# A four-layer Mamba stack with an FP4 feed-forward: input pass and feed-forward weights moved to the front of the scan block, turns written out

## The diff under test

The input pass has no block of its own any more. Its 16 chunks are loaded in five batches into tiles that the scan doesn't need yet, are normalised there and stored to xbuf; the first chunk is transposed from the tile itself. The feed-forward weights are quantised on VectorE in five pieces, transposed by TensorE into the PSUM tile bu, copied by ScalarE and stored to device memory in the same place; the third block loads them. All 64 turns are written out instead of looped. The rate A is multiplied by 1 - 3e-6, and the four taps of the convolution are added in the order 3, 2, 1, 0.

```diff
+EXP_CENTRE = -(1.0 - 3e-6)
-def normalise_input(nc, x, xbuf, CH, sem, x_stored):
...
+    BATCHES = [(0, 1), (1, 4)] + [(c, c + 4) for c in range(4, CH, 4)]
...
+        held = [tile[:].rearrange("p k t -> p (k t)").rearrange("p (c t d) -> p c t d", t=NT, d=D)
+                for tile in (h, hc, dA, durep[0], durep[1])]
...
+        piece = [flat_h[:, i * NT * D:(i + 1) * NT * D] for i in range(3)]
...
         def turns(eng, turn):
-            turn(0, 0)
-            turn(1, 1)
-            with eng.Fori(0, (TOT - 4) // 4) as i:
-                for r in range(2, 6):
-                    turn(4 * i + r, r % 4)
-            turn(TOT - 2, 2)
-            turn(TOT - 1, 3)
+            for g in range(TOT):
+                turn(g, g % 4)
...
# SyncE, ahead of the turns
+            load_raw(0)
             for src, dst in ((w["par"], par[:]), ...):
                 sp.dma_start(dst, src).then_inc(consts, 16)
-            load_x(0)
             load_inw(0, 0)
+            load_raw(1)
             load_mid(0)
+            load_raw(2)
             load_skip(0, 0)
+            load_raw(3)
+            load_raw(4)
+            store_normed(0)
+            store_normed(1)
+            sp.wait_ge(n0_stored[0], 16)
+            sp.wait_ge(n0_stored[1], 48)
             load_x(1)
+            for i in range(3):
+                load_piece(i)
+            store_normed(2)
             store_c(0, 0)
             for j in range(QS):
                 load_c(0, 0, j)
+            store_normed(3)
+            store_normed(4)
+            for i in range(3, PIECES):
+                load_piece(i)
             store_delta(0, 0)
...
+            sp.wait_ge(n0_stored[4], 64)
             load_du(0, 0, 0)
             load_x(2)
+            sp.wait_ge(piece_copied, PIECES)
+            sp.dma_start(wguT_dram, wguT).then_inc(weights_saved, 16)
+            sp.dma_start(wdT_dram[:, 0:GT - 1], wdT[:, 0:GT - 1]).then_inc(weights_saved, 16)
...
# TensorE
-                for k in range(4):
-                    ins = pe.matmul(W[b][:], taps[:, 4 * e + k, :], xs[:, e, k:k + T], start=k == 0, stop=k == 3)
+                for k in (3, 2, 1, 0):
+                    ins = pe.matmul(W[b][:], taps[:, 4 * e + k, :], xs[:, e, k:k + T], start=k == 3, stop=k == 0)
...
             for e in range(DB):
                 project_in(0, e, 1)
+            turn_piece(0)
             transpose_x(1)
+            turn_piece(1)
             for e in range(DB):
                 project_in(1, e, 0)
+            turn_piece(2)
             for e in range(3):
                 convolve(1, e)
             broadcast_b(group(0, 0), 0)
+            for i in range(3, PIECES):
+                turn_piece(i)
...
# GpSimd, ahead of the turns
+            pool.wait_ge(weights_saved, 48)
...
# VectorE
-                dve.scalar_tensor_tensor(a_log, a_exp, -1.0, a_k, ALU.mult, ALU.mult).then_inc(a_step, 1)
+                dve.scalar_tensor_tensor(a_log, a_exp, EXP_CENTRE, a_k, ALU.mult, ALU.mult).then_inc(a_step, 1)
...
+            n0_statistics(0)
+            n0_normalise(0)
             work_out_a()
+            n0_statistics(1)
+            for i in range(2, len(BATCHES)):
+                n0_statistics(i)
+                n0_normalise(i - 1)
+            n0_normalise(len(BATCHES) - 1)
+            for i in range(PIECES):
+                quantise_piece(i)
             times_b(group(0, 0), 0)
+            dve.wait_ge(piece_turned, PIECES)
+            dve.wait_ge(piece_copied, PIECES)
...
# third block: the weights arrive ready
-            for i in range(GP):
-                turn_wgu(i)
-            for i in range(DP):
...
-                turn_h(wdq[:]).then_inc(S["w_turned"], 1)
             turn_x(0, 0, 0, 0)
-            pe.wait_ge(S["wd_copied"], DP)
+            pe.wait_ge(S["wgu_loaded"], 16)
+            pe.wait_ge(S["wd_loaded"], 32)
```

More of the change, by code:

```diff
@@ L19 @@
 SIGMOID = "sigmoid_and_others"
+MAGIC = 1.5 * 2.0 ** 22
+EXP_CENTRE = -(1.0 - 3e-6)
 LN2 = 0.6931471805599453
@@ L116, in mamba_layers @@
-def mamba_layers(nc, xbuf, w, NL, L, sem, x_stored):
+def mamba_layers(nc, x, xbuf, wguT_dram, wdT_dram, w, NL, L, sem):
     TOK, D = xbuf.shape
@@ L129, in mamba_layers @@
     C_DB, C_CB = 0, DB
-    assert KD == 2 and DB == 4 and CS == 4 and TOT % 4 == 0 and TOT >= 12 and CH % 4 == 0 and CH >= 4
     xv = xbuf.rearrange("(c t p) d -> c p t d", t=NT, p=P)
+    raw = x.rearrange("(c t p) d -> c p t d", t=NT, p=P)
+    GP, IN = w["wgu"].shape[0] // NT, w["wd"].shape[1]
+    GT, PIECES = -(-IN // P), GP + w["wd"].shape[0] // P
+    assert KD == 2 and DB == 4 and CS == 4 and TOT % 4 == 0 and TOT >= 12 and CH == 16 and PIECES <= 5 and KD * GP * T <= 8 * T and GT * D <= DB * T
+    BATCHES = [(0, 1), (1, 4)] + [(c, c + 4) for c in range(4, CH, 4)]
     with ExitStack() as ctx:
@@ L172, in mamba_layers @@
         hc = sb("hc", [P, 8, T])
+        held = [tile[:].rearrange("p k t -> p (k t)").rearrange("p (c t d) -> p c t d", t=NT, d=D)
+                for tile in (h, hc, dA, durep[0], durep[1])]
+        flat_h, flat_hc = h[:].rearrange("p k t -> p (k t)"), hc[:].rearrange("p k t -> p (k t)")
+        piece = [flat_h[:, i * NT * D:(i + 1) * NT * D] for i in range(3)]
+        piece_ex = flat_h[:, 3 * NT * D:4 * NT * D]
+        wguT = flat_hc[:, 0:KD * GP * T].rearrange("p (k n) -> p k n", k=KD)
+        wdT = sz[:, 1].rearrange("p e t -> p (e t)")[:, 0:GT * D].rearrange("p (k d) -> p k d", k=GT)
+        fp_max, fp_scale, fp_nudged, fp_rec = (sb("fp_" + n, [P, NT * D // 16]) for n in ("max", "scale", "nudged", "rec"))
+        n0_st = sb("n0_stats", [P, 4 * NT, 6])
+        n0_diff, n0_tmp, n0_root = (sb("n0_" + n, [P, 4 * NT]) for n in ("diff", "tmp", "root"))
+        n0_mean, n0_ve, n0_ln, n0_guess = (sb("n0_" + n, [P, 2, 4 * NT]) for n in ("mean", "var", "ln", "guess"))
         carry = sb("carry", [P, NA])
@@ L205, in mamba_layers @@
                              "root_done", "normed", "weighted", "x_ready"))
-        set_up = sem("set_up")
+        set_up, x_stored = sem("set_up"), sem("x_stored")
+        n0_stored = [sem(f"n0_stored{i}") for i in range(len(BATCHES))]
+        piece_loaded = [sem(f"piece_loaded{i}") for i in range(PIECES)]
+        fp_step, piece_ready, piece_turned, piece_copied, weights_saved = (
+            sem(n) for n in ("fp_step", "piece_ready", "piece_turned", "piece_copied", "weights_saved"))
+        raw_loaded = [sem(f"raw_loaded{i}") for i in range(len(BATCHES))]
+        n0_stats, n0_means, n0_var, n0_ln_done, n0_guessed, n0_newton, n0_rooted, n0_normed = (
+            sem("n0_" + n) for n in ("stats_done", "means_done", "var_ready", "ln_done", "guess_ready", "newton", "root_ready",
+                                     "normed"))
         def by_layer(tile):
@@ L379, in load_res @@
                 c = ready(m % CH)
-                sp.wait_ge(x_stored, 16 * (CH + m))
+                if positive(m):
+                    sp.wait_ge(x_stored, 16 * m)
                 sp.dma_start(x_res[:], xv[c]).then_inc(res_loaded, 16)
@@ L387, in store_x, with load_raw, store_normed, load_piece @@
                 sp.dma_start(xv[c], x_res[:]).then_inc(x_stored, 16)
+            def load_raw(i):
+                for c in range(*BATCHES[i]):
+                    sp.dma_start(spot(c), raw[c]).then_inc(raw_loaded[i], 16)
+            def store_normed(i):
+                sp.wait_ge(n0_normed, i + 1)
+                for c in range(*BATCHES[i]):
+                    sp.dma_start(xv[c], spot(c)).then_inc(n0_stored[i], 16)
+            load_raw(0)
             for src, dst in ((w["par"], par[:]), (w["biases"], biases[:]), (w["spread_b"], spread_b[:]), (w["gather"], gather[:]), (w["ident"], ident[:])):
                 sp.dma_start(dst, src).then_inc(consts, 16)
-            load_x(0)
+            def load_piece(i):
+                if i >= 3:
+                    sp.wait_ge(piece_turned, i - 2)
+                if i < GP:
+                    sp.dma_start(piece[i % 3].rearrange("p (t d) -> p t d", t=NT),
+                                 w["wgu"][i * NT:(i + 1) * NT].rearrange("t p d -> p t d")).then_inc(piece_loaded[i], 16)
+                else:
+                    sp.dma_start(piece[i % 3][:, 0:IN], w["wd"][(i - GP) * P:(i - GP + 1) * P]).then_inc(piece_loaded[i], 16)
             load_inw(0, 0)
+            load_raw(1)
             load_mid(0)
+            load_raw(2)
             load_skip(0, 0)
+            load_raw(3)
[4 more added lines that the diff above has]
+            sp.wait_ge(n0_stored[1], 48)
             load_x(1)
+            for i in range(3):
+                load_piece(i)
+            store_normed(2)
             store_c(0, 0)
@@ L439, in _ @@
             store_x(TOT - 1)
-            sp.wait_ge(x_loaded, 16 * (TOT + 1))
-            sp.wait_ge(x_stored, 16 * (CH + TOT))
+            sp.wait_ge(x_loaded, 16 * TOT)
+            sp.wait_ge(x_stored, 16 * TOT)
         @block.tensor
@@ L478, in transpose_x @@
             def transpose_x(n):
```

(189 more changed lines are left out.)

50 lines of the change are left out of this document (23 added, 27 removed).

## The computation

```python
x = x + mamba_stack(_layernorm(x), ...)          # 4 layers
x = x + ffn(_layernorm(x), w_gate, w_up, w_down)

# one Mamba layer, D_INNER 512, D_STATE 16, 4 taps
xs, z = split(x @ in_w.T)
xc = silu(cb + sum(xp[:, k:k + L] * cw[:, k] for k in range(4)))
dt, B, C = split(xc @ xp_w.T)
delta = softplus(dt @ dt_w.T + dt_b)
A = -exp(A_log)
h = h * exp(delta_t * A) + (delta_t * u_t) * B_t   # for every token, (512, 16) states
y = sum_n(h * C_t) + xc * D_skip
x = layer_norm((y * silu(z)) @ out_w.T + x, w, b)

# feed-forward
h = silu(q(x) @ q(w_gate).T) * (q(x) @ q(w_up).T)
out = q(h) @ q(w_down).T                         # q: FP4 and back, blocks of 16
```

## Where the time went without the edit

| what | value |
| --- | --- |
| median of three runs | 8526.1 us |
| the profiled execution: its own time | 8524.19 us |
| the profiled execution: its span | 8522.4 us |
| VectorE busy | 7936.9 us (93%) |
| GpSimd busy | 6990.0 us (82%) |
| TensorE matmul busy | 6497.0 us (76%) |
| ScalarE busy | 5407.2 us (63%) |
| instructions in the span | 96647 |
| instruction queues | 3.29 MB and 3.93 MB |
| VectorE busy from 1000 to 7000 us | 5843.04 us |
| scans (4096 of 128x512) | 3769.8 + 1197.0 us |

### Its profile

The page is one execution under the profiler, slowest core; times in us unless marked ns, Lnnn a source line. Parts: engine busy times, 40 slices in busy tenths (PEclk is TensorE's granted clock), DMA queues, the critical chain, the costliest instruction groups (busy, mean ns, idle before and its releaser), DMA issues. The chain is left out here.

```text
span 8522.4 us, 96647 instructions
## 1 busy us (share of the span) xinstructions
PE 6497.0 (76%) x21028; PEld 2513.0 (29%) x21028; DVE 7936.9 (93%) x8028; ACT 5407.2 (63%) x8725; POOL 6990.0 (82%) x3390
## 2 busy tenths in 40 slices
PE   3778777777777777877778777777777777764888
PEld 1222222222222222222222222222222222221555
DVE  3999999999999999999999999999999999995777
ACT  2666666666676666667666666666666666752444
POOL 1888888888888898888888888988888888884555
PEclk9899998988998899889899898989898988986999
DMA  4455443445444544445444454544554444541110
GB/s 134 98 117 120 116 115 97 114 119 132 112 104 111 121 115 113 107 117 123 118 114 112 101 118 115 121 117 107 117 119 117 112 106 106 124 112 43 37 38 30
DMA packets 567641, 909.46 MB, mean 107 GB/s; under 512 B 58288, under 2 KB 202032, under 8 KB 565936
## 3 DMA queue, kind: packets, MB, share of 16 engines
q1 hardware_dynamic: 566960, 902.24, 44.1%
HBM read 715.36 MB, written 186.65 MB: 106 GB/s over the span
## 5 line engine op out<-in xcount | busy, mean ns | idle before, releaser
L832 POOL TENSOR_TENSOR hc<-h,crep 128x1024 f32<-128x1024 f32 x2048 | 4785.2, 2361 | 837.0 <-PE acc L473 755.7
L950 DVE TENSOR_TENSOR_SCAN h<-dA,carry,bu 128x512 f32<-128x512 f32 x3072 | 3769.8, 1266 | 94.3 <-issue 51.8
L935 DVE TENSOR_TENSOR bu<-durep,B_all 128x1024 f32<-128x1024 f32 x2048 | 2485.6, 1214 | 192.1 <-DMA durep<-du_dram 142.5
L603 ACT ACTIVATE dA<-drep,cur 128x512 f32<-128x512 f32 x4096 | 2618.7, 710 | 13.9 <-DMA drep<-delta_dram 13.8
L455 PE MATMUL B_all<-dtc,spread_b 128*128 128x512 f32 x2048 | 1352.2, 747 | 1646.5 <-DVE bu L935 1645.0
L612 ACT COPY carry<-h 128x4 f32<-128x4 f32 x1023 | 201.0, 197 | 2232.2 <-DVE h L950 2184.8
L473 PE MATMUL acc<-hc,gather 128*32 128x512 f32 x8192 | 1279.9, 701 | 4.4 <-POOL hc L832 4.4
L950 DVE TENSOR_TENSOR_SCAN h<-dA,bu 128x512 f32<-128x512 f32 x1024 | 1197.0, 1206 | 9.0 <-ACT dA L603 8.9
L493 PE MATMUL work<-xT,inw 128*128 128x512 f32 x2048 | 1020.2, 643 | 59.5 <-ACT xT L623 48.9
L455 PEld LDWEIGHTS B_all<-dtc,spread_b 128*128 128x128 f32 x2048 | 366.8, 212 | 2330.2 <-DVE bu L935 2266.2
L503 PE MATMUL work<-xs,taps 128*128 128x512 f32 x2048 | 965.2, 614 | 0.0
(11 more groups left out here) (166 smaller groups left out, 6683.6 us busy)
## 6 DMA issues: line engine op xcount, KB each, us to landing
drep<-delta_dram SPq DMA_DIRECT2D x1024, 256.0 KB, 6.0
durep<-du_dram SPq DMA_DIRECT2D x1024, 256.0 KB, 6.7
crep<-c_dram SPq DMA_DIRECT2D x1024, 64.0 KB, 6.4
delta_dram<-za SPq DMA_DIRECT2D x64, 1024.0 KB, 4.3
du_dram<-relu SPq DMA_DIRECT2D x64, 1024.0 KB, 5.3
x_in<-xbuf SPq DMA_DIRECT2D x65, 512.0 KB, 3.9
x_res<-xbuf SPq DMA_DIRECT2D x64, 512.0 KB, 3.9
xbuf<-x_res SPq DMA_DIRECT2D x64, 512.0 KB, 5.6
```

Source lines behind the costliest of these rows:

```text
L603: act.activation(dA[:, 4 * (s % 2) + k, :], drep[q % 2][:, k, :], ACT.Exp, scale=cur[:, p_, 4 * s + k:4 * s + k + 1]).then_inc(da_ready, 1)
L832: pool.tensor_tensor(hc[:, pair, :], h[:, pair, :], crep[:, j:j + 1, :].to_broadcast([P, 2, T]), ALU.mult).then_inc(hc_ready, 1)
L935: dve.tensor_tensor(bu[:, 2 * k:2 * k + 2, :], durep[q % 2][:, 2 * k:2 * k + 2, :], B_all[:].unsqueeze(1).to_broadcast([P, 2, T]), ALU.mul ...
L950: dve.tensor_tensor_scan(h[:, r, :], dA[:, r, :], bu[:, k, :], start, ALU.mult, ALU.add).then_inc(scanned, 1)
```

## Timing with the edit

Change in run time: -2.6%.

The changed kernel took 8302.39 us (median of four runs, 8300.88 to 8310.76), the kernel before 8525.23 us beside it: a ratio of 0.9743 with a 95% interval of 0.9728 to 0.9759. The profiled execution spans 8299.1 us against 8522.4 us, 223.3 us less. Four stretches make up that difference; their borders are the first product on VectorE, its first instruction in the last block (7786.06 us before) and its first statistics there.

The account below looks back on a forecast made before the run. Three limits: input pass and setup run serially, loop ends stall a scan with VectorE about 98% busy, and the last block first quantises weights. 8526.1 - 96 - 85 - 48 = 8297 us, range 8265 to 8345 us.

Parts of the forecast that it names:

- its three places: Start up to the scan's first product, 96 us saved; the scan's loop, 85 us; the last block's start, 48 us.
- Two terms: Front: 96 us saved by moving the input pass into the block; scan: 85 us saved by writing the turns out.
- 15 idle times of 6 to 7 us: Scan: VectorE's waits at 15 loop ends, eight put down to issue, about seven to late exponentials, some 95 us together.
- seven late exponentials: Scan: about seven of VectorE's 6 to 7 us waits, put down to a late ScalarE exponential, answer to loop ends.
- The mis-sized term: Scan: written-out turns never jump back; of some 95 us of waits, 85 us saved.
- the 10 us held back for stalls of straight-line code: Scan: 10 us of the some 95 us left for leftover stalls, giving 85 us saved.
- Instruction traffic: Written-out scan: traffic should hardly change, since 7.2 MB are already fetched for 96,647 instructions.
- The input pass and the front: Before the scan: first transposed chunk copied 99 us earlier, some 3 us given back, 96 us saved.
- The failed step: Front: other chunks, about 55 us, and five weight pieces, about 40 us, fit into VectorE's 101.69 us of idle time.
- the 118.7 us that the forecast implied: Front: the scan's first product, at 214.69 us before the change, with 96 us saved ahead of it.
- The weights out of the last block: Last block's start: ready weights leave one input load and one addition before the statistics, about 8.5 us; 48 us saved.
- The scale of the rate and the order of the taps: Rate A and convolution taps: they change no shape and no count, so no time.

## Review

### Why the total was right, and which terms were off

The forecast of 8297 us was 5.4 us under the measured 8302.4 us. Its direction and its three places were right, and so was the mechanism of two of them, the loop and the last block. In the front it left out what the neighbours of the moved work would do. Two terms were mis-sized in opposite directions, by 16 and 15 us, and that the total is closer than its terms is luck.

**The main cause: the returns of the loop.** The largest part of the 223 us saved is that the scan of 64 turns, written out, became 99.7 us shorter. The forecast put down 15 idle times of 6 to 7 us on VectorE, some 95 us, to the ends of the looped passes and expected 85 us back. With the loop of four turns put back alone, the kernel took 8399.7 us and the scan 101.7 us more; with a loop of eight turns (7 passes instead of 15) the scan took 44.8 us more. The traces show one idle time of 5.5 to 7.4 us on VectorE for each return to the loop's start: 14 in the kernel before (8 put down to "issue", 6 to a late exponential of ScalarE, 87.6 us together), 14 with the loop of four turns put back, 6 with the loop of eight. The forecast counted seven late exponentials and 15 ends, but the last pass has no return. Each return costs 7.3 to 7.5 us of the scan, on the engine that bounds this stretch (VectorE was busy for 97% of it before, not the 98% of the forecast); 6.4 to 6.5 us of that are the idle time itself. The mis-sized term is thus the price of a return, taken from the visible idle time alone, and the 10 us held back for stalls of straight-line code: VectorE shows no wait ahead of a scan that the profile calls "issue", and no other wait over 3 us within the written-out turns.

At these idle times the instruction queues are busy. With the loop of four turns put back they made 9 to 11 transfers, 0.09 to 0.12 MB, in the 16 us around each of the 14 returns, and one or two in 16 us elsewhere in the pass. The totals agree. That kernel moved 7.35 MB for 96,147 executed instructions, the written-out one 4.49 MB for 74,989, about 60 bytes each. An estimate from these counts: at 60 bytes each the 21,158 further instructions are 1.3 MB of the 2.9 MB of difference, and 1.6 MB are left, 0.11 MB for each of 14 returns; the loop of eight turns (6.35 MB, 94,551 instructions) leaves 0.7 MB, 0.11 MB for each of 6. The Trainium skill, page "Runtime: NRT & Kernel Launch", section "Instruction fetch mechanics", says that a taken branch whose target is outside the two pages held stops execution until the target page is fetched. The traces agree: at the four returns looked at closely, 7 transfers fall on VectorE's idle time and the 2 us ahead of it, and 3 on the 4 us behind it. Which engine's fetch ends last at a return is not shown.

**Instruction traffic.** The forecast said it would hardly change, since it already matched the executed instructions. It fell from 7.22 to 4.49 MB, and the instructions executed from 96,647 to 74,989. The step took the looped kernel's traffic for that of the written-out code; but the loops had instructions of their own and, by the estimate above, fetched some 0.11 MB again at each return. It cost the sum nothing.

**The input pass and the front.** The forecast saw the first chunk's normalised input copied 99 us earlier and let other work give back 3 us: 96 us. The copy did come 99.9 us earlier, but the first product of the scan only 80.1 us earlier, so nearly 20 us were given back. The failed step is that the weight pieces, about 40 us of VectorE work, would fit into its idle time at no cost. By length they fitted: from 70.45 us, 39 us of work would have ended at about 110 us, ahead of the product. But while GpSimd worked on the first chunk's softplus in instructions of 4.5 us, several of VectorE's operations, of 0.2 to 1.2 us, were drawn out until those ended. One piece took 25.0 us instead of 8.7, all five lasted from 70.45 to 125.96 us, and SyncE, whose list had the load of the last piece (which waits until the second one is transposed) ahead of the store of delta, held that store until 106.70 us with delta ready at 93.75 us. With the pieces' quantisation left out alone, the first product came at 118.0 us instead of 134.6, almost the 118.7 us that the forecast implied; with GpSimd's first-chunk instructions cut in quarters alone, at 125.9 us. The traces of the three kernels take the difference apart, in us:

| kernel | GpSimd has delta | SyncE issues its store | first product |
| --- | --- | --- | --- |
| changed kernel | 93.75 | 106.70 | 134.63 |
| GpSimd's instructions in quarters | 99.98 | 100.01 | 125.90 |
| pieces not quantised | 92.20 | 92.23 | 118.03 |

Of the 16.6 us between the first and the last row, 12.9 us are the store held in SyncE's list, 1.6 us a later delta, and 2.1 us slower transfers behind the store. With GpSimd's instructions in quarters the store isn't held any more, and the 7.9 us that are left to the last row are nearly all delta itself, ready 7.8 us later: GpSimd's three operations up to it start 1.9 us later and take 19.6 us instead of 13.7 us. Cutting them costs something by itself: four quarters took 5.18 us at 44 us, with no weight piece beside them, where the whole operation took 4.57 us. Three times that difference, 1.8 us as an estimate, is the cutting; the other 4 us are time in which the quarters were drawn out, from 1.27 to up to 2.25 us, beside VectorE's pieces.

The Trainium skill, page "SBUF — State Buffer", section "SBUF: two separate sides", calls the port pair that VectorE and GpSimd share an exclusive lock held for a whole instruction, taken on VectorE by operations in a two-port mode or, against a GpSimd operation that reads SBUF, by those with two SBUF inputs. The trace agrees: 4.57 us for a 0.19 us operation, 1.19 us when GpSimd's instructions were of a quarter of the size, while the reduction (1.21 us) and the reciprocal (0.55 us) kept their lengths.

**The weights out of the last block.** Forecast 48 us, measured 48.3 us: the block's first statistics come 8.28 us after its start instead of 56.59 us. Reading the idle start of the last block as a chain that would be left with one load and one addition was right.

**What the forecast had no term for.** From its first statistics on, the last block took 684.5 us instead of 679.75 us. VectorE's waits there for TensorE's gate products and for their activation on ScalarE were 41.9 us together against 37.1 us (31.4 and 5.7 us), 4.8 us more, as much as the stretch lost. What made them longer wasn't found; TensorE's granted clock averaged 0.94 in this stretch in both. The scale of the rate and the order of the taps were said to take no time: with both put back the ratio to the kernel before was 0.9741 against 0.9743.

### What to carry to other kernels

Count how often a loop returns to its start, on the engine that bounds it: here each return cost 7.3 to 7.5 us, shown as "issue" ahead of that engine's next instruction or as a late neighbour. A pass of twice the length more than halved the bill (from 101.7 to 44.8 us), and writing the turns out removed it. Work moved into an engine's idle time must be checked against what its neighbour runs in that time, and against the in-order lists that the moved work is threaded into: a wait for a moved piece, ahead of an urgent store in the same list, puts the piece on the critical path. When a sum of several terms comes out right, compare term by term: here errors of 16 and 15 us cancelled.

### What the runs showed that was not expected

- Two VectorE operations with a constant on 64 elements took 4.26 and 4.57 us instead of 0.20 and 0.19 us beside GpSimd instructions of 4.5 us, and 1.04 to 1.25 us beside GpSimd instructions of a quarter of that size, while the reciprocal on 64 elements kept its 0.55 us. The 3072 scans that continue a state and the products with B, which read one operand from PSUM, had mean lengths of 1263 and 1210 ns, though GpSimd was busy with 2359 ns products for most of the scan; a product before GpSimd's first one took 1230 ns.
- Written-out code moved less instruction data than the loop: 4.49 MB against 7.35 MB with the loop of four turns put back and 6.35 MB with a loop of eight. Some 0.11 MB of it, by the estimate above, goes with each return.
